# Expert stage of a Mamba-2 and mixture-of-experts layer: outputs of four expert pairs repacked into three full tiles for the scatter-add

**Profiler page.** One profiled execution on the slowest core, in us unless ns is written; L12 is line 12 of the kernel. 1 busy time (PEld: TensorE's weight loads), 2 busy tenths in 40 slices (PEclk: granted clock), 3 DMA queues, 4 the chain that ended last, 5 costly groups with the idle time before them and its releaser, 6 DMA issues.

```text
span 807.0 us, 12056 instructions
## 1 busy us (share of the span) xinstructions
PE 656.0 (81%) x3221; PEld 432.3 (54%) x3221; DVE 531.0 (66%) x1641; ACT 290.9 (36%) x706; POOL 283.0 (35%) x307
## 2 busy tenths in 40 slices
PE   3658898899989899988989999978551888787893
PEld 2236475556647556645755765756431545454551
DVE  2546568976888896897888688866876433343330
ACT  3344443444444444553444444232010322222220
POOL 3233333423242323332324243231101445554442
PEclk9789898999999899998989999978875866667555
DMA  8001001011102102102010200200202566677642
GB/s 289 6 2 58 1 1 32 2 40 47 34 1 86 32 0 85 32 0 85 0 33 0 85 6 0 85 1 1 85 0 79 153 158 168 143 176 175 162 108 27
DMA packets 38505, 50.06 MB, mean 62 GB/s; under 512 B 4192, under 2 KB 33600, under 8 KB 38336
## 3 DMA queue, kind: packets, MB, share of 16 engines
q1 hardware_dynamic: 32320, 40.17, 16.3%
q0 software_dynamic: 6144, 9.44, 6.7%
HBM read 34.63 MB, written 13.93 MB: 60 GB/s over the span
## 4 chain that ended last, share of the span: by engine, by line
DVE 33%; PE 27%; DMA 18%; issue 14%; ACT 4%; POOL 1%; DVEq 1%; POOLq 1%; ACTq 0%; SPq 0%
DMA out_y<-g,sidxi 18%; PE bR L566 9%; DVE acc L1221 6%; PE bR L581 4%; PE bY L522 2%; DVE acc L1224 2%; PE bY L523 2%; DVE first L1429 2%; DVE sc L1322 2%; PE bSEG L476 1%; DVE dtv L1200 1%; DVE keys L1432 1%; DVE kfirst L1449 1%; PE bY L525 1%; DVE xr L1170 1%
## 5 line engine op out<-in xcount | busy, mean ns | idle before, releaser
L566 PE MATMUL bR<-xnT,win 128*128 128x512 f32 x288 | 155.6, 678 | 29.2 <-DVE acc L1224 27.5
L566 PEld LDWEIGHTS bR<-xnT,win 128*128 128x128 f32 x288 | 57.1, 213 | 90.1 <-issue 50.3
L1051 POOL TENSOR_TENSOR xc<-cth,acc 128x512 f32<-128x512 f32 x40 | 51.0, 1275 | 144.1 <-ACT cth L802 143.4
L1221 DVE SCALAR_TENSOR_TENSOR acc<-bR,cw,acc 128x511 f32<-128x511 f32 x80 | 59.8, 747 | 23.3 <-ACT acc L795 20.3
L1130 POOL DMA_INDIRECT out_y<-g,sidxi x32 | 50.9, 1591 | 67.5 <-DMA out_y<-g,sidxi 50.1
L1058 POOL TENSOR_TENSOR sq<-sq 128x256 f32<-128x256 f32 x32 | 23.3, 728 | 125.2 <-ACT sq L869 125.2
L581 PE MATMUL bR<-wout,g 128*128 128x256 f32 x256 | 63.0, 409 | 2.6 <-DVE ms L1289 2.6
L581 PEld LDWEIGHTS bR<-wout,g 128*128 128x128 f32 x256 | 52.2, 207 | 11.6 <-DVE ms L1289 3.4
L522 PE MATMUL bY<-xc,dskip_diag 128*128 128x128 f32 x256 | 54.3, 295 | 0.9 <-ACT csT L845 0.9
L735 PE MATMUL bY<-wdr,sz 96*128 96x256 f32 x128 | 54.4, 567 | 0.5 <-ACT sz L968 0.5
L523 PE MATMUL bY<-Wt,xd 128*128 128x128 f32 x256 | 51.3, 283 | 0.0
(11 more groups left out here) (193 smaller groups left out, 1412.8 us busy)
## 6 DMA issues: line engine op xcount, KB each, us to landing
wgu<-in_w_gate SPq DMA_DIRECT2D x32, 192.0 KB, 2.6
wgu<-in_w_up SPq DMA_DIRECT2D x32, 192.0 KB, 2.9
wdr<-in_w_down SPq DMA_DIRECT2D x32, 192.0 KB, 4.1
rows<-xr SPq DMA_DIRECT2D x8, 640.0 KB, 3.3
xin<-in_x SPq DMA_DIRECT2D x8, 512.0 KB, 3.7
xres<-in_x SPq DMA_DIRECT2D x8, 512.0 KB, 5.9
out_y<-yo SPq DMA_DIRECT2D x8, 512.0 KB, 4.8
win<-in_w_in SPq DMA_DIRECT2D x1, 1156.0 KB, 5.8
```

The source lines that it names most:

```text
L566: last = mm(dst[:], win[:, k, m * P:(m + 1) * P], xnT[:, k, :], start=(k == 0), stop=(k == KD - 1))
L1051: tt(xc[:, par, c], cth[:, n % 2], acc[:, n % 2], ALU.mult).then_inc(xc_ready, 1)
L1221: stt(a[:, k:L], src[:, 0:L - k], cw[:, c, 3 - k:4 - k], a[:, k:L], ALU.mult, ALU.add).then_inc(conv_step, 1)
```

**Timings so far.**

- time, median of 3 runs: 803.64 us (801.41 to 808.27)
- span of the profiled execution: 807.0 us
- mean granted TensorE clock: 0.851
- PE busy: 656.0 us (81%)
- DVE, ACT, POOL busy: 531.0, 290.9, 283.0 us
- share of `out_y<-g,sidxi` (scatter-add) in the chain that ended last: 18% of the span
- L1130 POOL, issue of the scatter-adds: x32, 50.9 us busy, 67.5 us idle before
- token lists done, expert stage begins: about 618 us
- 740 to 780 us: PE, DVE, ACT, POOL busy: 36.4, 13.4, 10.3, 19.6 us

**Reference program.**

```python
flat_e = topk_ids.reshape(-1)
order = jnp.argsort(flat_e)
se = flat_e[order]
pos = jnp.arange(Tn * K) - jnp.searchsorted(se, se, side='left')
tok = order // K
valid = pos < CAP
slot = jnp.where(valid, pos, CAP)
buf = jnp.zeros((E, CAP + 1, H), x.dtype).at[se, slot].set(x[tok])[:, :CAP]
h = jax.nn.silu(jnp.einsum('ech,ehf->ecf', buf, w_gate)) * jnp.einsum('ech,ehf->ecf', buf, w_up)
out = jnp.einsum('ecf,efh->ech', h, w_down)
gathered = out[se, jnp.minimum(pos, CAP - 1)] * valid.astype(x.dtype)[:, None]
w = topk_w.reshape(-1)[order].astype(x.dtype)[:, None]
y = jax.ops.segment_sum(gathered * w, tok, num_segments=Tn)
shared = jax.nn.silu(x @ ws_gate) * (x @ ws_up) @ ws_down
return x_residual + y + shared
```

**Change tried.** The stage is unrolled. The output of each pair, not yet summed by token, is kept in `y2` (four pairs). The 4 x 96 = 384 rows are packed into three tiles of 128 by matmuls with a 0/1 matrix `same`, which also adds up the rows of one token in a tile. The token numbers are packed in the same way before the stage (`place`, `tokP`), and all token rows are broadcast there too. 24 scatter-adds of 128 rows replace 32. The hidden rows are transposed (`turn_hidden`), as `sum_tokens` had done that on its way. The weight ring has 8 places, the ring of gathered rows 8 instead of 4.

```diff
-WRING = 4
+WRING = 8
+XRING = 8
+TT = E * CAP // P
+LOT = 4
+PER_LOT = 3
+def overlaps(c):
+    return (c, c + 1)
...
             def expert_weights(i):
+                slot = i % WRING
+                if i >= WRING:
                     sp.wait_ge(down_ready, i - WRING + 1)
+                elif i >= WRING // 2:
+                    sp.wait_ge(y_ready, at(NSEQ - 1, TILES, TILES - 1))
...
+            pe.wait_ge(place_ready, 1)
+            for c in range(PER_LOT):
+                for b in overlaps(c):
+                    last = mm(bY[:, c * 8:(c + 1) * 8], place[:, 2 * c + b - c], tokT[:, b:ET:LOT],
+                              start=(b == c), stop=(b == c + 1))
+            last.then_inc(tokp_ready, 1)
...
-                mm(bSM[:, 0:P], tokc[:, n % 2].to_broadcast([P, P]), ident[:], start=True, stop=True
-                   ).then_inc(rowb_ready, 1)
+            def token_rows(r):
+                pe.wait_ge(packed_ready, 1)
+                if r >= 2:
+                    pe.wait_ge(row_copied, r - 1)
+                for u in range(4):
+                    last = mm([bSM, bCS][r % 2][:, u * P:(u + 1) * P],
+                              tokP[:, 4 * r + u:4 * r + u + 1].to_broadcast([P, P]), ident[:], start=True, stop=True)
+                last.then_inc(row_ready, 1)
...
-                for e in range(2):
-                    r = slice(e * 64, (e + 1) * 64)
-                    last = mm(bR[e][0:F, 0:P], ehs[r, n % 2], eq[r, n % 2], start=True, stop=True)
-                last.then_inc(hsum_ready, 1)
+            def turn_hidden(i):
                 pe.wait_ge(ehs_ready, i + 1)
+                if i >= 2:
+                    pe.wait_ge(ht_copied, i - 1)
+                tr(bR[i % 2][0:F, 0:P], ehs[:, i % 2], ident[:]).then_inc(ht_ready, 1)
+            def down(i):
+                pe.wait_ge(ht_copied, i + 1)
+                if i > 0:
+                    pe.wait_ge(y2_copied, i)
                 for e in range(2):
-                    last = mm(bY[:, 0:D], hsum[:, n % 2, e], wdr[:, n, e], start=(e == 0), stop=(e == 1))
+                    last = mm(bY[e * 64:(e + 1) * 64, 0:D], hT[:, i % 2, e * 64:(e + 1) * 64],
+                              down_w[i % WRING][:, e], start=True, stop=True)
                 last.then_inc(down_ready, 1)
+            def combine(t):
+                lot, c = divmod(t, PER_LOT)
+                pe.wait_ge(same_ready, t + 1)
+                pe.wait_ge(y2_copied, LOT * lot + c + 2)
+                if t >= 2:
+                    pe.wait_ge(oc_ready, t - 1)
+                elif t == 0:
+                    pe.wait_ge(row_copied, TT // 4)
+                for b in overlaps(c):
+                    last = mm([bSM, bCS][t % 2][:, 0:D], same[:, t % 4, b - c], y2[:, b],
+                              start=(b == c), stop=(b == c + 1))
+                last.then_inc(out_ready, 1)
+            for r in range(TT // 4):
+                token_rows(r)
+            turn_tokens(0)
+            for i in range(ET + 2):
+                if i + 1 < ET:
+                    turn_tokens(i + 1)
+                if 1 <= i <= ET:
+                    turn_hidden(i - 1)
+                if i < ET:
+                    gate_up(i)
+                if 1 <= i <= ET:
+                    down(i - 1)
+                if i >= 3 and (i - 2) % LOT > 0:
+                    combine((i - 2) // LOT * PER_LOT + (i - 2) % LOT - 1)
...
+            def copy_down(i):
+                act.wait_ge(down_ready, i + 1)
+                lot, n = divmod(i, LOT)
+                if lot > 0:
+                    act.wait_ge(out_ready, PER_LOT * (lot - 1) + min(n + 1, PER_LOT))
+                fn(y2[:, n], bY[:, 0:D], ACT.Copy).then_inc(y2_copied, 1)
+            def copy_out(t):
+                act.wait_ge(out_ready, t + 1)
+                if t >= 4:
+                    act.wait_ge(scattered, 16 * (t - 3))
+                fn(oc[:, t % 4], [bSM, bCS][t % 2][:, 0:D], ACT.Copy).then_inc(oc_ready, 1)
...
+            def scatter(t):
+                pool.wait_ge(oc_ready, t + 1)
+                pool.wait_ge(sidx_ready, t + 1)
+                if t > 0:
+                    pool.wait_ge(scattered, 16 * t)
+                else:
+                    pool.wait_ge(y_stored, 1 + 16 * NSEQ)
...
-            for n in range(3):
-                gather(n, n)
-            expert_schedule(pool, expert_step)
+            for i in range(XRING):
+                gather(i)
+            for t in range(TT):
+                scatter(t)
+                for i in range(XRING + (LOT * t + 1) // PER_LOT, XRING + (LOT * (t + 1) + 1) // PER_LOT):
+                    if i < ET:
+                        gather(i)
...
+            def same_token(t):
+                lot, c = divmod(t, PER_LOT)
+                dve.wait_ge(row_copied, t // 4 + 1)
+                ts(eq, token_row(t), tokP[:, t:t + 1], None, ALU.is_equal).then_inc(eq_ready, 1)
+                if t >= 4:
+                    dve.wait_ge(out_ready, t - 3)
+                for b in overlaps(c):
+                    last = ts(same[:, t % 4, b - c], token_row(t), tokT[:, LOT * lot + b:LOT * lot + b + 1],
+                              member[:, 2 * c + b - c:2 * c + b - c + 1], ALU.is_equal, ALU.mult)
+                last.then_inc(same_ready, 1)
...
+            for i in range(ET):
+                if i % LOT < PER_LOT:
+                    same_token(i // LOT * PER_LOT + i % LOT)
+                weight_of(i)
+                activate(i)
```

More of the change, by code:

```diff
@@ L194, in build @@
         idxT = sb("idxT", [P, ET], I32)
[L195 to L198, removed]
+        tokP = sb("tokP", [P, TT])
+        beyond = sb("beyond", [P, TT])
+        wgu = sb("wgu", [P, WRING // 2, 2, 2, KD, F])
+        wdr = sb("wdr", [F, WRING // 2, 2, D])
         wcol = sb("wcol", [P, 2, 1])
[L200 to L204, removed]
+        cnt = sb("cnt", [P, TT])
+        sidx = sb("sidx", [P, TT])
+        sidxi = sb("sidxi", [P, TT], I32)
+        member = sb("member", [P, 2 * PER_LOT])
+        flat, used = {"g": g[:].rearrange("p a h l -> p (a h l)"), "sz": sz[:].rearrange("p a h l -> p (a h l)"),
+                      "xc": xc[:].rearrange("p a c l -> p (a c l)")}, {"g": 0, "sz": 0, "xc": 0}
         def part(n, of="g", rows_=P):
@@ L208, in part @@
             return flat[of][0:rows_, used[of] - n:used[of]]
-        xg = part(WRING * ROW).rearrange("p (n d) -> p n d", n=WRING)
+        xg = part(XRING * ROW).rearrange("p (n d) -> p n d", n=XRING)
         xgT = part(2 * D).rearrange("p (n k q) -> p n k q", n=2, k=KD)
-        oc = part(2 * D).rearrange("p (n d) -> p n d", n=2)
-        eq = part(2 * P).rearrange("p (n q) -> p n q", n=2)
-        eqs = part(2 * P).rearrange("p (n q) -> p n q", n=2)
+        eth, ehg, ehs = (part(2 * F).rearrange("p (n q) -> p n q", n=2) for _ in range(3))
+        hT = part(2 * P, rows_=F).rearrange("p (n q) -> p n q", n=2)
         PAIRS = NSEQ // 2 - 1
@@ L218, in build, with token_row @@
         cat = part(2 * (2 * PAIRS * CAP + L), "sz", E).rearrange("p (n q) -> p n q", n=2)
-        eth, ehg, ehs = (part(2 * F, "sz").rearrange("p (n q) -> p n q", n=2) for _ in range(3))
-        hsum = part(4 * P, "sz", F).rearrange("p (n e q) -> p n e q", n=2, e=2)
+        gate_up_w, down_w = [wgu[:, n] for n in range(WRING // 2)], [wdr[:, n] for n in range(WRING // 2)]
+        for n in range(WRING // 2):
+            gate_up_w.append(part(4 * KD * F, "xc").rearrange("p (g e k f) -> p g e k f", g=2, e=2, k=KD))
+            down_w.append(part(2 * D, "xc", F).rearrange("p (e d) -> p e d", e=2))
+        y2 = acc[:].rearrange("p n (m d) -> p (n m) d", d=D)
+        oc = cth[:].rearrange("p n (m d) -> p (n m) d", d=D)
+        same = Wt[:].rearrange("p n (m b) q -> p (n m) b q", b=2)
+        eq = csT[:, 0, 0]
+        eqs = csT[:, 0, 1]
+        place = sq[:].rearrange("p n h q -> p (n h) q")
+        rowP = [Ex[:].rearrange("p n h q -> p (n h q)"), xd[:].rearrange("p n h q -> p (n h q)"),
+                datri[:].rearrange("p n h q -> p (n h q)")]
+        def token_row(t):
+            return rowP[t // 8][:, (t % 8) * P:(t % 8 + 1) * P]
         bTR = bank("bTR")
@@ L279, in build @@
         wx_loaded = [S_(f"wx_loaded{n}") for n in range(WRING)]
-        idxc_ready, gathered = S_("idxc_ready"), [S_(f"gathered{n}") for n in range(WRING)]
+        gathered = [S_(f"gathered{n}") for n in range(XRING)]
         scattered = S_("scattered")
@@ L347, in schedule @@
             iteration(NSEQ, 0, False, False, True, (False, True))
[L349 to L357, removed]
         block = ctx.enter_context(nc.Block())
@@ L381, in _, with expert_weights @@
             sp.dma_start(out[T:T + P, :], zrow[:, 0:D]).then_inc(pad_stored, 16)
-            def expert_weights(i, slot, reuse):
-                if reuse:
+            def expert_weights(i):
+                slot = i % WRING
+                if i >= WRING:
                     sp.wait_ge(down_ready, i - WRING + 1)
```

(160 more changed lines are left out.)

67 lines of the change are left out of this document (19 added, 48 removed).

**After the run.** The kernel now needs 4.1% less time.

The changed kernel takes 768.94 us (median of 4 runs, 767.64 to 773.8) against 802.81 us for the kernel before (4 runs): ratio 0.9587, 95% interval 0.9545 to 0.9628, 33.9 us less. A second, later set of runs gave 769.39 against 803.21 us, ratio 0.9561 (0.9513 to 0.9609), 33.8 us less. The profiled executions have spans of 807.0 and 766.1 us. That of before was a long one (808.27 us, the longest of its four), so the two traces differ by 41 us, and not by 34.

A forecast was written before the change was run, and what follows sets the result against it. The prediction took the last 190 us to be bound by scatter-adds, each waiting for the one before. It summed 803.6 - 41.8 + 6 + 7 + 4 to about 779 us, between 765 and 800 us.

The forecast's parts named there:

- The scatter-adds bound the stage, and eight links leave the chain: In the last 190 us, each scatter-add waits for the one before; removing 8 at 5.22 us each saves 41.8 us.
- More weight traffic per microsecond lengthens the links that are left: In the scatter-add chain, denser weight loads lengthen each remaining transfer by an estimated 0.3 us, 7 us in all.
- The first scatter-add comes 6 us later: At the stage's start, 24 row broadcasts come first and the first scatter waits for the second pair's repacking: 6 us.
- TensorE comes close to being the limit: In the expert stage, a pair takes 4.1 to 4.3 us against 3.9 us the scatters allow, costing about 4 us.
- The clock rises to 0.8 to 0.9: TensorE's granted clock in the scatter-add stage, 0.70 and 0.54 before, rises to 0.8 to 0.9 with matmuls closer together.
- The other side: TensorE's clock stays near 0.54, 32 pairs at 6.6 us take 211 us, ending near 845 us; slower given 0.06.

**Why the prediction was right, and which of its terms were off.**

The main cause: the stage is a chain of scatter-adds that wait for each other, and the change takes eight links of it out (a link is the time from the start of one scatter-add's issue to the next). With eight scatter-adds of zeros put back into the changed kernel's chain, and nothing else changed, it took 806.7 us against 769.4 us without them and 802.4 us before. With the unrolling and the rings of eight given to the kernel before, and its 32 scatter-adds kept, it took 802.5 us. The eight links are worth 37.4 us (806.74 - 769.39; with the scatter of the runs some 34 to 43 us), and all the rest of the change together costs 4.3 us (806.7 - 802.4). The two make up the gain of 33 to 34 us by the way they are taken, so their sum is no check of its own; the check is that the loop and the rings alone gained nothing.

Point by point:

- *The scatter-adds bound the stage, and eight links leave the chain, worth 8 x 5.22 = 41.8 us.* Right in kind. The reading had a slip: there are 32 starts from 631.90 to 799.93 us, so 31 intervals in 168.0 us, 5.42 us each; the 167.1 us that it divided by 32 held only 31 transfers. The greater fault is that the mean was taken as the price of a link. A link takes 4.65 us at the end of the stage, where only scatter-adds are left, and the eight put back cost 4.7 us each, 37.4 us.
- *More weight traffic per microsecond lengthens the links that are left, 7 us in all.* This is the step that failed, together with the one before it. Issue to landing of the median scatter-add did not grow by 0.3 us but went from 4.3 us to 4.1 and 4.2 us. The changed kernel loads the weights of 24 pairs within the stage however many links it has, and what this costs is a sum and not a price per link. What the links take beyond 4.65 us each is 16.0 to 16.8 us over its 23 links, and 15.7 us over 31 with the links of zeros added (13.6 us over the 31 of the unrolled kernel before with rings of eight). With the loads of those 24 pairs left out it was 3.0 us, and the kernel took 756.9 instead of 769.4 us. So the term, whose 0.3 us a link was an estimate from no row, was not +7 us but at most 0: with a ring of four, 28 pairs are loaded within the stage, and that sum was larger, 23.9 us over the 31 links of the kernel before and 20.9 us over the 23 of the changed kernel with its ring cut to four. Both are traces of the longest execution of their set, 5.5 and 2.6 us above its median, and may overstate it.
- *The first scatter-add comes 6 us later.* It came 8.3 us later: 22.6 us after the token lists were done instead of 14.3 us. The timeline of the changed kernel shows how (columns: start us, us, engine, line, operation, tiles, count):

```profile
613.53 2.73 PE L707 MATMUL bY<-tokT,sq 128*128 128x8 f32 x12 [0.69 <-DVE idxT L1650]
...
616.55 2.08 PE L737 MATMUL bSM<-ident,tokP 128*128 128x128 f32 x8 [0.28 <-DVE tokP L1655]
...
621.33 1.06 PE L737 MATMUL bCS<-ident,tokP 128*128 128x128 f32 x8
...
624.12 0.40 PE L716 MATMUL bXT<-ident,g 128*128 128x128 f32 x2
```

The packing of the token numbers takes 2.7 us and the six rounds of broadcasts run from 616.55 to 624.3 us; only then is the first pair turned, 10.8 us after the lists (4.6 us in the kernel before). That is 6.2 of the 8.3 us; the other 2.1 us lie between this and the first scatter-add, which now waits for two pairs. The first round takes 2.08 us and the later ones 1.06 to 1.13 us for the same eight matmuls: the granted clock is 0.51 of full speed from 600 to 618 us, so at the lower of its two levels (1.2 and 2.4 GHz) nearly all the time, after TensorE had been idle for 9.8 us up to 612.55 us, and 0.90 from 618 to 632 us. This part is read from the trace and was tested by no run of its own.
- *TensorE comes close to being the limit: 3.5 us a pair at full clock, 4.1 to 4.3 us at the clock expected, a few microseconds more.* Wrong, and one row had shown it. One pair with all its inputs there, in the timeline of TensorE after:

```profile
649.04 0.27 PE L746 MATMUL bR<-ident,g 128*96 128x128 f32 x1
649.24 0.88 PE L727 MATMUL bSEG<-wgu,g 128*64 128x192 f32 x8
649.95 0.61 PE L753 MATMUL bY<-xc,g 96*64 96x256 f32 x4
650.49 1.13 PE L767 MATMUL bSM<-acc,Wt 128*128 128x256 f32 x4
651.45 0.39 PE L716 MATMUL bXT<-ident,g 128*128 128x128 f32 x2
651.68 0.27 PE L746 MATMUL bR<-ident,g 128*96 128x128 f32 x1
```

From one pair to the next it is 651.68 - 649.04 = 2.64 us, not 3.5 us, with a whole repacking in it where the forecast took three quarters of one. Some of the difference is overlap: the five durations add up to 3.28 us, but each matmul starts before the end that the profile gives for the one ahead, and the forecast had added durations. The rest is the down product. It took 0.61 us instead of 1.13 us for as many columns streamed; its two experts now fill one half of the array's columns each. The gate and up product already did so before: in the rows of the kernel before 8 matmuls of 192 columns took 0.88 us while 4 of 256 took 1.13 us, 0.57 and 1.10 ns a column. The Trainium skill says so too ("TensorEngine Tiling (Array Packing)", Overview): with at most 64 columns in the stationary operand the array can be set up as two, for up to twice the speed. The trace agrees, 1.13 / 0.61 = 1.85. Only the repacking still takes 1.13 us for four matmuls of 256 columns.
- *The clock rises to 0.8 to 0.9.* It did, 0.84 to 0.94. The reason given, matmuls closer together, was neither borne out nor refuted. Between 660 and 700 us there were more matmuls than before, 163 records instead of 143, but TensorE was busy for less of the time, 26.6 of 40 us instead of 30.8 us. No run separates the two.
- *The other side: the clock stays near 0.54, TensorE needs 6.6 us a pair and the kernel ends near 845 us.* It did not come about. Short stretches at half the clock are there, in which the repacking took 2.08 us (at 646.03 us), but with 2.64 us a pair at full clock there was room for them.

Sum as forecast: -41.8 + 6 + 7 + 4 = -24.8 us, 779 us. As the runs have it: -37.4 for the links and +4.3 for all the rest of the change, 33.1 us less. The measured time lies 10 us below the forecast. It is that near because errors of opposite sign partly cancel: the links were priced 4.4 us too high, which hid part of the 7 us for crowding and the 4 us for TensorE, which no run shows. The traces put +8.3 us of the rest ahead of the first scatter-add, so about 4 us are given back elsewhere. The deeper weight ring, which takes four pairs' loads out of the stage, is the likely place: with four places instead of eight the changed kernel took 773.2 us, 4 us more. The intervals overlap, so this is likely and not settled.

What is left of the links' excess, 16 us, looked as if it were gathers stuck behind scatter-adds, since TensorE waits 27 us for them. But with the gathers issued four pairs earlier those waits were no longer among the long ones and the kernel took 776.5 us, 7 us more; and with the weight loads left out the excess fell to 3.0 us while TensorE still waited 16.6 us for gathers.

**What to carry to other kernels.**

A chain of dependent transfers is priced by its undisturbed link, read where the least else moves (here the last five), and by the traffic beside it as a sum of its own; a mean link mixes the two, and then every link taken out is priced too high and a penalty for crowding is added that does not come. Put back only the number of links, with transfers of zeros, and the chain can be told from everything else that a rewrite brought along. A long wait off the chain (27 us on gathers) is no promise: taken away, it moved to another engine.

**What the runs showed of the hardware.**

- An indirect scatter-add of 128 rows of 1 KB takes 4.65 us from start to start when each waits for the one before, steadily so over five links, with 3.6 to 3.8 us of it from issue to landing. The Trainium skill ("DMA: Bandwidth & Descriptors", Anatomy of one DMA) gives some 2 us of fixed cost a DMA and says that most of it is the receipt of the last write; no run here varied the size, so how much of the 4.65 us is fixed, and what of it is that receipt, was not shown.
- Weight loads beside them cost a sum that did not grow with the number of links: 16 to 17 us for 24 pairs' loads at a DMA share of 0.90 falling to 0.65 over 23 links, and 13.6 and 15.7 us at a share of about 0.70 over 31. With 28 pairs within the stage two traces show 21 and 24 us. Without these loads it was 3.0 us, and the median scatter-add landed after 3.8 us instead of 4.1 to 4.2 us.
- The same program finished the part ahead of the stage at 613.3 us in one execution and at 616.3 us in another.
